# Expert feed-forward over 83 pairs of half tiles instead of 115 tiles, with the second bias multiplied ahead of the experts

### What does this kernel compute?

```python
logits = xf @ Wr + br
topk_logits, topk_idx = jax.lax.top_k(logits, 2)
gates = softmax(topk_logits, axis=1)
combine = zeros((T, 64)).at[arange(T)[:, None], topk_idx].add(gates)
for e in range(64):                      # W1[e]: 128x256, W2[e]: 256x128
    h = relu(xf @ W1[e] + b1[e])
    y = h @ W2[e] + b2[e]
    out = out + combine[:, e:e + 1] * y
...
x = x + gnn(layernorm(x), adj, Wq, Wk)
x = x + ffn(layernorm(x), Wr, br, W1, b1, W2, b2)
```

### Which lines change?

The tiles of 128 rows of one expert become pairs of halves: each half has 64 rows, an expert takes as many halves as it needs, and two neighbouring halves, of one expert or of two, make a pair, 83 in all. The rows are transposed together; then each half's transposed rows are held in one half of TensorE's columns, W1 streams past them (the first half's out of its store, the second half's out of a copy that VectorE makes up to three pairs ahead), and the hidden layer comes out with the rows on the partitions. ScalarE copies it, TensorE transposes it twice, VectorE adds the bias and clips in four parts, one for each half of rows and of hidden units, and each half goes through W2 in its column half. ScalarE copies the second half's W2. The row and expert numbers are loaded by SyncE in eights and by the other engines in fours. The shares of the second bias are multiplied in seven units of up to four tiles, six of them ahead of the experts, in place of products that filled TensorE's waits.

```diff
 NPAD = TILES * P
 BLOCKS = TILES // 2
 PAIRS = TILES // 2
-CAP = NPAD + P
+H = P // 2
+CAP = NPAD + H
 ROW = D + 2
-FTILES = (2 * N_TOK + N_EXP * (P - 1)) // P
+HALVES = (2 * N_TOK + N_EXP * (H - 1)) // H
+FPAIRS = -(-HALVES // 2)
 RING = 12
-TURNS = FTILES // RING
-REST = FTILES - TURNS * RING
+TURNS = FPAIRS // RING
+REST = FPAIRS - TURNS * RING
 XS_ROWS = N_EXP * CAP
 YT_ROWS = 2 * NPAD
...
-
-        combt = gf[0:N_EXP, 0:4 * P].rearrange("p (s u n) -> p s u n", s=2, u=2)
+        ntf, cin, cex, ends, last_row = (gf[:, n * N_EXP:(n + 1) * N_EXP] for n in range(5))
+        cnti, nti = (gf[:, n * N_EXP:(n + 1) * N_EXP].bitcast(i32) for n in (5, 6))
+        inds = [[p32[:, g, n * N_EXP:(n + 1) * N_EXP] for n in range(3)] for g in range(2)]
+        tv = sb("tv", [P, 2, 4], fp32)
+        table = plo[0:1, 0:2, :].rearrange("o s n -> o (s n)").bitcast(i32)
 
         p32f = p32[:, :, :].rearrange("p r n -> p (r n)")
         xt = p32f[:, 0:2 * P].rearrange("p (s n) -> p s n", s=2)
-        w1s = p32f[:, 2 * P:2 * P + 2 * W1C].rearrange("p (s n) -> p s n", s=2)
-        ht = p32f[:, 6 * P + 4:10 * P + 4].rearrange("p (s h n) -> p s h n", s=2, h=2)
+        combt = plo[0:N_EXP, 2:4, :].rearrange("p r n -> p (r n)").bitcast(fp32)
+        hc = p32f[:, 2 * P:6 * P].rearrange("p (s h n) -> p s h n", s=2, h=2)
+        ht = p32f[:, 6 * P:10 * P].rearrange("p (s h n) -> p s h n", s=2, h=2)
+        w1b = [p32f[:, (10 + 2 * s) * P:(12 + 2 * s) * P] for s in range(3)]
+        w1b.append(plo[:, 2:4, :].rearrange("p r n -> p (r n)").bitcast(fp32)[:, 0:HID])
+        w2b = phi[:, :, :].rearrange("p r n -> p (r n)").bitcast(fp32).rearrange("p (s n) -> p s n", s=4)
 
         rings = big[:, 5 * NPAD:]
         xg = rings[:, 0:RING * ROW].rearrange("p (s n) -> p s n", s=RING)
...
+        hp = [accf[0], accf[1]]
+        htp = [spare[:, :], score[3][:, :]]
         yp = [score[2], route]
 
-        cbp = [score[0], score[1]]
-        b2p = [accf[0], accf[1], spare[:, :], score[3][:, :]]
+        cbp = [score[2]] * 6 + [score[0]]
+        b2p = [accf[1], spare[:, :], accf[0]]
 
 
         x_in_s = [sem(f"x_loaded{c}") for c in range(len(X_CHUNKS))]
...
@@ -325,12 +333,16 @@
                         stage(i - lag)
...
 
-        def entry_registers(eng, name, n=RING):
+        def entry_registers(eng, name, n):
             return [eng.alloc_register(f"{name}{c}") for c in range(n)]
 
-        def load_entries(eng, regs, col, n, top):
-            eng.load(regs[:n], table[0:1, ds(col, n)])
-            return [eng.snap(r, min_val=0, max_val=top) for r in regs[:n]]
+
+        def held_entries(eng, regs, top):
+            return [eng.snap(r, min_val=0, max_val=top) for r in regs]
+
+        def load_entries(eng, regs, col, top):
+            eng.load(regs, table[0:1, ds(col, len(regs))])
+            return held_entries(eng, regs, top)
 
         block = ctx.enter_context(nc.Block())
...
@@ -346,8 +358,8 @@
             for s in range(2):
                 load_adj(s, s)
             sp.wait_ge(const_s, 1)
-            sp.dma_start(xs.rearrange("(e r) d -> r e d", r=CAP)[0:P],
-                         padrow[:, None, :].to_broadcast([P, N_EXP, ROW]))\
+            sp.dma_start(xs.rearrange("(e r) d -> r e d", r=CAP)[0:H],
+                         padrow[0:H, None, :].to_broadcast([H, N_EXP, ROW]))\
               .then_inc(padw_s, 16)
             for c in range(2):
                 sp.dma_start(yt[c * NPAD + N_TOK:(c + 1) * NPAD, :], padrow[0:NPAD - N_TOK, 0:D])\
...
-            first = load_entries(sp, row_regs, P, 4, XS_ROWS - P)
+            row_regs = entry_registers(sp, "row", 8)
+            rows = []
             for c in range(2):
                 sp.wait_ge(scat_s[c], 64 * (BLOCKS // 2 + (1 - c)))
 
             def load_turn(it, n):
-                for c0 in range(0, n, 4):
-                    some = min(4, n - c0)
-                    if isinstance(it, int) and it == 0 and c0 == 0:
-                        rows = first
-                    else:
-                        rows = load_entries(sp, row_regs[c0:], it * RING + (P + c0), some, XS_ROWS - P)
-                    for c in range(c0, c0 + some):
-                        wait_scattered(sp, it, c)
-                        sp.dma_start(xg[:, c, :], xs[ds(rows[c - c0], P), :]).then_inc(xg_s[c], 16)
-
-            expert_tiles(sp, load_turn)
-
-            sp.wait_ge(hp_s, FTILES + 2)
-            sp.wait_ge(w1s_s, FTILES)
+                for c in range(n):
+                    if c % 4 == 0:
+                        rows[:] = load_entries(sp, row_regs, it * (2 * RING) + (2 * P + 2 * c), XS_ROWS - H)
+                    wait_scattered(sp, it, c)
+                    for s in range(2):
+                        sp.dma_start(xg[H * s:H * s + H, c, :], xs[ds(rows[2 * (c % 4) + s], H), :])\
+                          .then_inc(xg_s[c], 16)
+
+            expert_pairs(sp, load_turn)
+
+            sp.wait_ge(relu_s, FPAIRS + 2)
+            sp.wait_ge(w1b_s, FPAIRS)
             sp.wait_ge(ypad_s, 32)
             load_results(sp)
...
@@ -717,93 +727,139 @@
                     body(it * 2 + u, u)
             body(BLOCKS - 1, 0, ahead=False)
             pe.wait_ge(accread_s, BLOCKS - 1)
-            idle = acc[1][:, 0, :], id16[:, :], fx[:, 0, 0:2 * P]
-            stay_awake(*idle, 40)
+            idle = score[3][:, 0:2 * P], id16[:, :], fx[:, 0, 0:2 * P]
+
+
+            def transpose_gates(u, t1=4):
+                pe.wait_ge(cmb_s, min(2 * u + 2, BLOCKS))
+                if u >= 1:
+                    pe.wait_ge(cbc_s, u)
+                for t in range(t1):
+                    last = nc.tensor.transpose(cbp[u][0:N_EXP, P * t:P * t + P], comb[:, 4 * u + t, :], id32[:, :])
+                last.then_inc(cbt_s, 1)
+
+            def b2_share(u, t1=4):
+                pe.wait_ge(cbc_s, u + 1)
+                if u >= 3:
+                    pe.wait_ge(b2a_s, u - 2)
+                for t in range(t1):
+                    last = mm(b2p[u % 3][:, P * t:P * t + P], combt[:, P * t:P * t + P], b2[:, :],
+                              start=True, stop=True)
+                last.then_inc(b2_s, 1)
+
+            transpose_gates(0)
+            stay_awake(*idle, 8)
+            transpose_gates(1)
+            b2_share(0)
+            stay_awake(*idle, 4)
+            b2_share(1)
+            transpose_gates(2)
+            stay_awake(*idle, 8)
             for k in range(PAIRS):
                 route_step(BLOCKS - 1, 0, k)
                 if k == 8:
-                    stay_awake(*idle, 18)
+                    pe.wait_ge(accread_s, BLOCKS)
+                    b2_share(2)
+                    transpose_gates(3)
+                    stay_awake(*idle, 4)
 
             for n, c in enumerate((csum[:, :], c_all[:, 0, 0, :], c_all[:, 0, 1, :])):
                 last = mm(score[0][:, 0:N_EXP], ones[:, :], c, start=(n == 0), stop=(n == 2))
             last.then_inc(cnt_s, 1)
-            stay_awake(*idle, 30)
-
-            pe.wait_ge(tv_s, 1)
-            for c in range(2):
-                last = mm(score[1][0:1, P * c:P * c + P], tv[:, c:c + 1], id32[:, :], start=True, stop=True)
-            last.then_inc(tr_s, 1)
-            stay_awake(*idle, 48)
-
-
-            def transpose_tile(it, c):
-                pe.wait_ge(xg_s[c], it * 16 + 16)
+            b2_share(3)
+            transpose_gates(4)
+            stay_awake(*idle, 14)
+
+            for g in range(2):
+                pe.wait_ge(tv_s, g + 1)
+                for c in range(2):
+                    last = mm(score[1][0:1, P * (2 * c + g):P * (2 * c + g) + P], tv[:, g, c:c + 1], id32[:, :],
+                              start=True, stop=True)
+                last.then_inc(tr_s, 1)
+            b2_share(4)
+            transpose_gates(5)
+            stay_awake(*idle, 8)
+            b2_share(5)
+            stay_awake(*idle, 8)
+
+
+            def transpose_pair(it, c):
+                pe.wait_ge(xg_s[c], it * 32 + 32)
                 pe.wait_ge(xt_s, it * RING + (c + 1))
                 nc.tensor.transpose(xtp[c % 2][:, 0:P], xg[:, c, 0:D], id32[:, :]).then_inc(xtp_s, 1)
 
-            def hidden(it, c):
+
+            def hidden(it, c, first):
                 pe.wait_ge(xt_s, it * RING + (c + 3))
-                pe.wait_ge(w1s_s, it * RING + (c + 1))
-                pe.wait_ge(h0_s, it * RING + (c + 1))
-                pe.wait_ge(h1_s, it * RING + (c + 1))
+                pe.wait_ge(hc_s, it * RING + (c + 1))
+                pe.wait_ge(w1b_s, it * RING + (c + 1))
+                mm(hp[c % 2][0:H, 0:HID], xt[:, c % 2, 0:H], w1_sb[:, ds(first * W1C, HID)],
+                   start=True, stop=True, skip_group_check=True)
+                mm(hp[c % 2][H:P, 0:HID], xt[:, c % 2, H:P], w1b[c % 4],
+                   start=True, stop=True, skip_group_check=True).then_inc(hp_s, 1)
+
+            def transpose_hidden(it, c):
+                pe.wait_ge(hc_s, it * RING + (c + 3))
```

(309 more changed lines are left out.)

30 lines of the change are left out of this document (13 added, 17 removed).

### Where does the old version spend its time?

How to read it: one execution, slowest core, us unless ns; L and a number is a source line. 1 busy time by engine, 2 the same in 40 slices (tenths; PEclk the granted TensorE clock), 3 DMA queues, 4 the chain that set the end, 5 groups by cost and what they waited for, 6 DMA issues and landing times.

```text
span 526.6 us, 16704 instructions
## 1 busy us (share of the span) xinstructions
PE 476.7 (91%) x5267; PEld 430.2 (82%) x5268; DVE 394.2 (75%) x1037; ACT 332.4 (63%) x802; POOL 282.2 (54%) x333
## 2 busy tenths in 40 slices
PE   6765999999999999999999999899999999999980
PEld 5433899999999999999999999778888877888850
DVE  3887659899999999999999997755555554555427
ACT  4776676766667667666666666207777766776730
POOL 6776105255273462643725527424777777777740
PEclk8899799999999999999999999999999999999995
DMA  8990686564846737527346267413333333322119
GB/s 338 221 173 0 270 306 226 228 227 162 331 151 219 270 139 300 174 115 269 106 173 205 84 247 293 147 32 93 86 94 86 87 91 87 78 55 51 36 44 346
DMA packets 38867, 87.43 MB, mean 166 GB/s; under 512 B 6623, under 2 KB 30016, under 8 KB 34100
## 3 DMA queue, kind: packets, MB, share of 16 engines
q1 hardware_dynamic: 32980, 79.89, 46.5%
q0 software_dynamic: 5344, 6.91, 4.1%
q10 hardware_dynamic: 512, 0.23, 0.2%
HBM read 74.14 MB, written 16.96 MB: 173 GB/s over the span
## 4 chain that ended last, share of the span: by engine, by line
PE 75%; DVE 8%; POOL 6%; issue 6%; DMA 2%; ACT 1%; POOLq 0%; DVEq 0%; SPq 0%; ACTq 0%
PE score L635 19%; PE acc L653 7%; PE acc L657 7%; PE acc L655 7%; PE score L632 7%; PE acc L750 6%; PE score L762 5%; PE route L762 5%; PE spare L750 3%; PE score L742 3%; POOL w_sb L474 2%; PE score L750 2%; PE acc L576 2%; DVE w_sb L978 1%; POOL yt L557 1%
## 5 line engine op out<-in xcount | busy, mean ns | idle before, releaser
L635 PE MATMUL score<-big 128*128 (+1 forms) x1014 | 158.9, 275 | 0.0
L861 ACT ACTIVATE p<-score 128x512 f32<-128x512 f32 x169 | 101.0, 598 | 74.9 <-PE score L635 56.0
L557 POOL DMA_INDIRECT yt<-big x115 | 112.7, 980 | 43.2 <-ACT big L910 21.8
L1009 DVE TENSOR_TENSOR plo<-p,phi 128x512 f16<-128x512 f32 x169 | 120.4, 719 | 13.9 <-ACT phi L862 11.3
L653 PE MATMUL acc<-fx,phi 128*128 128x129 f16 x676 | 124.4, 220 | 1.6 <-DVE plo L1009 1.6
L657 PE MATMUL acc<-fx,plo 128*128 128x129 f16 x676 | 124.8, 222 | 0.0
L655 PE MATMUL acc<-fx,phi 128*128 128x128 f16 x676 | 124.2, 219 | 0.0
L862 ACT ACTIVATE phi<-score 128x512 f16<-128x512 f32 x169 | 100.5, 595 | 0.0
L632 PE MATMUL score<-idm,big 128*128 128x128 bf16 x676 | 93.3, 220 | 0.2 <-DVE big L956 0.2
L635 PEld LDWEIGHTS score<-big 128*128 128x128 f16 x1014 | 85.7, 98 | 4.1
L523 POOL DMA_INDIRECT xs<-pay,posi x52 | 66.7, 1282 | 26.7 <-DVE posi L1101 14.6
(11 more groups left out here) (154 smaller groups left out, 827.2 us busy)
## 6 DMA issues: line engine op xcount, KB each, us to landing
big<-adj_in SPq DMA_DIRECT2D x26, 1664.0 KB, 7.3
w_sb<-w_in SPq DMA_DIRECT2D x8, 1032.0 KB, 9.6
big<-xs SPq DMA_DIRECT2D x115, 65.0 KB, 1.8
xs<-padrow SPq DMA_DIRECT2D x1, 4160.0 KB, 32.5
big<-w_in SPq DMA_DIRECT2D x1, 3328.0 KB
w_sb<-yt SPq DMA_DIRECT2D x4, 512.0 KB, 5.0
yt<-big POOLq DMA_INDIRECT x115, 2.2
big<-w_in SPq DMA_DIRECT2D x1, 1664.0 KB
```

The source lines that it names most:

```text
L557: pool.indirect_dma_start(out=yt[:, :], out_offset=bass.IndirectOffsetOnAxis(ap=xg[:, c, D:D + 1].bitcast(i32), axis=0), in_=ys[:, c, :], ...
L635: last = mm(o, qk[:, a, cols], qk[:, c, ds(b * 256, 256)], start=False, stop=(n == 2 and j == 1), skip_group_check=True)
L861: A(p32[:, r, :], score[r][:, :], ACT.Exp)
L1009: V.tensor_tensor(plo[:, r, :], p32[:, r, :], phi[:, r, :], ALU.subtract).then_inc(lo_s, 1)
```

### What were the times without the change?

| | |
|---|---|
| time, median of 3 | 528.16 us (527.63 to 529.2) |
| profiled execution: time / span | 528.46 us / 526.6 us |
| busy share of the span: TensorE, VectorE, ScalarE, GpSimd | 91%, 75%, 63%, 54% |
| 410 to 440 us: TensorE, VectorE, ScalarE, GpSimd busy | 27.73, 15.91, 21.40, 22.99 of 30 us |
| 470 to 500 us: the same | 27.85, 16.09, 21.55, 22.69 of 30 us |
| granted clock of TensorE in both | 1.00 |

### Did it help?

New time over old: 0.9962, so close to no change.

The changed kernel takes 527.59 us (median of 20, 525.12 to 529.41) against 529.16 us (median of 20) for the kernel before on the same chips: ratio 0.9962, 95% interval 0.9948 to 0.9975. It is faster, by about 0.4%, where 1.4% was forecast. The two profiled executions lie closer still, 526.3 us of span against 526.6 us, so they explain why the gain is small, and not its last microsecond or two.

A forecast was written before the change was run, and what follows sets the result against it. The prediction had GpSimd bound the experts' stretch before, with TensorE close behind, and TensorE after. Stretch, work ahead and end summed to 528 - 6 + 1 - 2 = 521 us, range 503 to 554.

The forecast's parts named there:

- what the prediction gave the whole stretch: Experts' stretch, first row fetch to end of last scatter: falls from 154 to about 148 us.
- the fill of the pipeline: Start of the experts' stretch: 3 us to fill the longer pipeline, on top of 145 us for the pairs.
- +1 for the work ahead of it: Ahead of the experts: the longer table and the bias additions there cost about 1 us.
- -2 for the end: Kernel's end: bias additions between the last result additions, 0.74 us for two, leave; 2 us or so saved.
- partial overlap of the column halves: TensorE's products of a pair: the halves overlap partly, so a pair takes 1.55 us before gaps.
- 0.2 us of gaps: TensorE, each pair: gaps and more frequent register loads raise 1.55 us to 1.75 us.
- halves that never overlap: TensorE, strongest way to a slower kernel: halves run one after the other, pair 2.3 us, kernel 566 us; slower 0.29.
- a float32 product's two records block the other half: TensorE's products: each is two records wanting the same half, hence partial overlap, 1.55 us a pair.
- GpSimd's 1.28 us a tile as the bound before: Experts' stretch before: scatter of 980 ns and about 0.3 us of issue, 147 us for 115 tiles.
- TensorE level at 1.2 to 1.28 us: Experts' stretch before: TensorE close behind GpSimd, five operations with their gaps taking 1.2 to 1.28 us a tile.
- the prediction's own row readings: TensorE before: two float32 products follow each other every 0.45 us, a transpose every 0.11 us.

### Why was the prediction wrong in its size?

**The main cause.** The time hardly changed because the start of the experts' stretch takes back what the pairs gain. From the first scatter of results to the last the kernel before needs 146.6 us (114 distances of 1.29 us), the changed one 140.6 us (82 of 1.715): 6.0 us gained. From the first table product, with which TensorE turns the finished table of tiles or pairs into a row, to the first scatter the kernel before needs 349.87 to 360.84 = 11.0 us, the changed one 349.69 to 366.80 = 17.1 us: 6.1 us lost. The last scatter starts at 507.43 us before and at 507.41 us after. That the 6.0 us equal what the prediction gave the whole stretch is luck: its own paces, 114 x 1.28 against 82 x 1.75, leave 2.4 us between first and last scatter. The timed ratio of 0.9962 leaves 2 us of gain, of which the traces place 0.3 us behind the last scatter; the rest is no larger than the differences between executions and isn't located.

**The step that failed: the fill of the pipeline.** The prediction took the stretch of the kernel before as 154 us, from the first row fetch to the end of the last scatter, and set against it 83 x 1.75 = 145 us plus 3 us of fill. But the 154 us hold 6.9 us from the first fetch (353.97 us) to the first scatter (360.84 us), before any pace counts. Measured alike, the changed kernel needs 354.65 to 366.80 = 12.2 us there, where the prediction put 3 us. The same sum with the old fill kept, 6.9 + 3 + 82 x 1.75 + 1.0 = 154.4 us, would have forecast no gain for the stretch; with what was measured the changed kernel's stretch is 153.7 us: 12.2 + 140.6 + 1.0, rounded. In the prediction's sum of -6 for the stretch, +1 for the work ahead of it and -2 for the end, the traces put -0.7, +0.7 (the first fetch at 354.65 in place of 353.97 us) and -0.3.

**What the longer start is made of.** A second group of table rows puts the last table product at 351.24 us, 1.4 us later than the single group's 349.87, and 1.55 us behind the first group's. Behind it TensorE works through bias shares, gate transposes and fillers (products whose results nobody uses, there to keep it busy) at the low clock until 360.0 us, while it was ready for the first rows at 356.0 us before. Then a pair has to pass two more hand-offs, hidden copy and second transposes: 360.03 to 366.80 = 6.8 us from first transpose to first scatter, where 356.00 to 360.84 = 4.8 us passed before. The three pieces, 1.55 us, 2.7 us (8.8 from last table product to first transpose against 6.1) and 1.9 us, make the 6.1 us. With 14 and 8 more fillers up to the table the first transpose came 2.9 us earlier, at 357.12 us, and the first scatter only 0.3 us earlier, as TensorE then waited for rows and its clock fell at 358 us instead of 352. Taking the 16 fillers behind the table away left the distance from table to first scatter at 17.05 us. Only with fillers reaching into the first pairs did the clock hold, and the distance fell to 14.6 us; but 156.7 us passed to the last scatter against 157.7, so between these two executions the clock is worth 1 us and is not the main part. How the 3.7 us that remain divide between the second group of table rows, the doubled fetches and the two more hand-offs, no run tells apart.

**The clock.** In the trace of the changed kernel the granted clock falls to 0.50, the level of 1.2 GHz, after TensorE was idle for 1.57 and 0.95 us about the first table product, and four bias-share products that took 1.16 us at 2.4 GHz, in the kernel with more fillers up to the table, took 1.95 to 2.07 us there. That removing filler products could cost this was missing from the prediction.

**The pace of the pairs: the right number from two wrong terms.** Forecast was partial overlap of the column halves, 1.55 us of stream, and 0.2 us of gaps: 1.75 us. Measured was 1.715 us, but with whole overlap: the first and the second half's hidden products start at 426.52 and 426.53 us, their second records at 426.79 and 426.80. Hidden 0.48, results 0.44 and three transposes of 0.11 us make 1.25 us of stream, and 0.47 us are gaps. With both halves put into one column half a pair took 2.34 us on average and the kernel 578.73 us, with 0.91 and 0.88 us for the same products: the overlap saves 0.87 us of stream, and 2.34 us is the 2.3 us that the prediction gave to halves that never overlap. That its 1.75 us came so near 1.715 is luck: too much stream stood against too few gaps. The Trainium skill, "TensorEngine Tiling (Array Packing)", Key Properties, says that different tiles can load weights and multiply in parallel; by that rule the halves overlap, and the trace agrees, to 0.01 us. The prediction's assumption that a float32 product's two records block the other half is refuted.

**The gaps.** Where full-width transposes follow the half-width products, a start at 427.33 us has the next at 427.54, 0.21 us later, where 0.11 us separate products of one kind; and from the last transpose's start to the hidden products it is 0.20 us. Between the first two transposes it is most often 0.17 us. Over 0.11 us each, the three add up to 0.25 us of gaps in a pair without a load, 1.50 us in all. The same section of "TensorEngine Tiling (Array Packing)" in the Trainium skill states that changing the tiling mode drains TensorE; the gaps at the two changes of width agree with it, and no run here separates that from the hand-off at the same place. Every second pair TensorE also loads four expert numbers. The view of the loading line in the changed kernel (minimum/median/maximum ns, first and last start us):

```profile
L344 PEldq TENSOR_LOAD <-plo x42: 328/333/516, 356.5 to 500.8; - x42
L344 SPq TENSOR_LOAD <-plo x21: 521/528/732, 353.5 to 487.1; - x21
```

42 loads of 0.33 us are 14 us, and they split the pairs into short and long ones (1.58 us from 426.52 to 428.10 us, then 2.01 us to 430.11): 0.43 us in every second pair is 0.22 us a pair, and with the 0.25 us above it makes the 0.47. With TensorE keeping its first numbers instead, so that most of its products use a wrong expert's weights, the kernel took 517.0 us, 10.6 us less than the changed one. So the frequent loads, a side effect of pairs that need two numbers each, hold back more than the whole change gains. That ScalarE and VectorE drop theirs too gave nothing more in the loop (131.9 us against 131.0 from first scatter to last), where SyncE's fetches set the pace by then.

**SyncE, which the prediction left out.** Each pair is fetched in two DMAs. The waits of SyncE's queue at the fetching line between 354 and 500 us, before (L402) and after (L411): us in total, times, longest.

```profile
SPq L402 <- DMA yt<-big: 65.7, 89, 2.2
```

```profile
SPq L411 <- DMA yt<-big: 2.4, 4, 1.7
```

Before, SyncE spent 65.7 us waiting for a slot of the ring to be scattered, so it had that much to spare. After, it waits 2.4 us in the 137.1 us from its first fetch to its last. Its 166 fetches take 468 ns each to issue (medians of the next rows, before and after), with the register work between them they start 0.65 us apart, and 21 loads of 528 ns come on top: it is only just ahead of TensorE.

```profile
L402 SPq DMA_DIRECT2D big<-xs x115: 332/333/496, 354.0 to 494.3; - x115
```

```profile
L411 SPq DMA_DIRECT2D big<-xs x166: 390/468/1234, 354.6 to 491.8; - x166
```

Where TensorE was made faster, by keeping its numbers, it waited 13.0 us in 25 places for fetched rows, and the pace stopped at 1.60 us instead of the 1.50 us that most pairs without a load show. In that kernel SyncE never waited for a slot between its first fetch at 356.0 us and its last at 487.4 us: 131.4 us, 1.60 us a pair, the same pace. So its queue is full and sets it. No run lightened SyncE's work, so what that would give isn't measured.

**GpSimd's relief was real and worth little.** The prediction had GpSimd's 1.28 us a tile as the bound before, with TensorE level at 1.2 to 1.28 us, and 83 scatters in place of 115. GpSimd was the bound, but TensorE wasn't level: where nothing held it back, seven tiles passed it between 361.79 and 368.80 us, 1.00 us each, and the prediction's own row readings (0.45 + 0.45 + 0.11 us) say the same. So TensorE alone would have passed 115 tiles in 115 us, an estimate from those seven; at 1.715 us a pair it needs 141. The trace after has GpSimd idle for 46.8 of 105 us. The bound moved from GpSimd's 147 us to TensorE's 141 us.

**The end.** Two microseconds were expected from the bias additions that left the last chunks; the chain of the kernel before held four of them, 0.74 us for two. VectorE's last addition does end 1.4 us earlier (522.10 + 0.69 = 522.79 us against 523.49 + 0.69 = 524.18). But the last output store took 3.1 us to land where it took 2.0 before, and the stretch from the last scatter's end to the kernel's end went from 18.2 to 17.9 us. The read-back of 3.4 MB and the output share the DMA engines. Windows of the kernel before and after (the last two numbers are DMA share and GB/s):

```profile
514.00:516.00 2.00, 0.00 (x0) 0.00 (x0) 1.72 (x2) 0.00 (x0) 0.00 (x0) 0.50 1.04 418
```

```profile
514.00:516.00 2.00, 0.00 (x0) 0.00 (x0) 1.90 (x2) 0.00 (x0) 0.00 (x0) 0.50 1.03 412
```

With 16 engines full at over 400 GB/s, less work for VectorE beside them moves the end by little; that is the reading of these rows, and no run changed it.

### What carries over to other kernels?

When a new pace is set against an old stretch, split the old stretch first into fill, pace and drain, and compare part with part: here 6.9 us of fill inside the old 154 us, left out on the new side, made the whole 6 us that were forecast for the stretch. A change that trades large steps for fewer, finer ones is to be costed on the queues as well as on the engines: here a register load in every second pair cost 0.43 us, over the whole loop more than the change gained, and two DMA issues of 0.47 us a pair stood right behind. An engine's busy share (TensorE's 91% here) doesn't tell what it has to spare; the distance of its starts where nothing holds it back does. Filler products are removed only where the trace shows that the clock holds without them, down to the first real work, and even then the fetch behind may take the gain.

### What did the hardware show that was not expected?

- Float32 products in the two column halves run fully side by side although each consists of two records: starts 0.01 us apart, 0.48 us for two of 256 columns, against 0.91 us in one column half.
- A load of four table entries into TensorE's registers takes 0.33 us of its queue, and costs 0.43 us of pace (2.01 against 1.58 us); where TensorE's queue was full, in the kernel with one column half, the gap disappeared.
- A row fetch half as large took SyncE longer to issue: 468 ns for 64 rows (32.5 KB) against 333 ns for 128 rows (65 KB). The runs don't show why.
